# Layer normalisations moved from GpSimd to VectorE, and adjacent partitions for the stacked parts of queries and keys

## The edit

The normalisation of `post_b` and `post_c` runs on VectorE for every kind of job. The same passes in the same order now stand in VectorE's list, and VectorE increments `turn_ready`. `quant_a`, which runs on VectorE behind them, no longer waits for that semaphore. The lengths in `Plan` change with it (1.75 us for a normalisation, 3.2 us with gain and shift, in place of 1.5 and 4.0 us on GpSimd), and one constant of a query or wide key move (0.35 to 0.3 us), so all lists are laid out anew. Apart from that, part `j` of a half of the stack goes to the eight adjacent partitions from `64 * hb + 8 * j` on, in place of every sixth partition from `64 * hb + j` on; queries and keys alike, so that the products are of the same pairs.

```diff
--- before.py
+++ after.py
@@ -455,7 +455,7 @@
             return ("SP",)
         if task in ("local", "mix") and not x.att.local:
             return ("NONE",)
-        if task in ("q_split", "k_split", "root", "post_c") or (task == "post_b" and x.post != "tail"):
+        if task in ("q_split", "k_split", "root"):
             return ("POOL",)
         if task in ("k_evac", "v_evac", "o_copy", "turn_evac", "back_evac", "gelu"):
             return ("ACT",)
@@ -534,15 +534,13 @@
             return len(heads) * (S - x.job.att.first_q[k]) / 1200.0 + 0.17
         if engine == "DVE":
             return {"post_a": {"norm": 2.0, "mlp": 3.4}.get(x.post, 2.7) if task == "post_a" else 0.0,
-                    "post_b": 6.0,
+                    "post_b": {"twice": 3.2, "tail": 6.0}.get(x.post, 1.75) if task == "post_b" else 0.0,
                     "q_evac": 0.8, "rq_evac": 2.3, "rk_evac": 2.3, "split": 0.6, "share": 0.7, "mix": 0.7, "quant_a": 1.8,
-                    "quant_b": 9.5}[task]
+                    "quant_b": 9.5, "post_c": 1.75}[task]
         if engine == "ACT":
             short = {"k_evac": 0.33, "v_evac": 0.26} if task in ("k_evac", "v_evac") and not x.att.wide else {}
             return short.get(task, 2.0 if task == "gelu" else 0.6)
         if engine == "POOL":
-            if task in ("post_b", "post_c"):
-                return 4.0 if task == "post_b" and x.post == "twice" else 1.5
             return 2.8 if task == "root" else 1.3 if task == "k_split" and not x.att.wide else 3.8
         return 0.0
 
@@ -674,7 +672,7 @@
                 moves = task in ("q_move", "k_move")
                 n = 1 if moves else 2 if x.job.att.wide else 4
                 free[engine] = at + 0.06 * n
-                queue = max(queue, free[engine]) + (0.1 if not moves else 0.35 if task == "q_move" or x.att.wide else 0.08)
+                queue = max(queue, free[engine]) + (0.1 if not moves else 0.3 if task == "q_move" or x.att.wide else 0.08)
                 end = queue + 1.7
             elif engine == "NONE":
                 end = at
@@ -1004,8 +1002,8 @@
             quant_no, gelu_no = numbered("DVE", "quant_b"), numbered("ACT", "gelu")
             gelus = [item[1] for item in plan.order["ACT"] if item[0] == "gelu"]
             turned_no = {}
-            for item in plan.order["POOL"]:
-                if item[0] in ("post_b", "post_c"):
+            for item in plan.order["DVE"]:
+                if item[0] == "post_c" or (item[0] == "post_b" and item[1].post != "tail"):
                     turned_no[item[1]] = len(turned_no) + 1
             turn_before = {j: atts[j.a - 1] if j.a else None for j in atts}
             groups_of = {}
@@ -1491,7 +1489,6 @@
                                                            op0=ALU.mult, op1=ALU.add).then_inc(free, 1)
                         elif task == "quant_a":
                             u = job.u
-                            dve.wait_ge(turn_ready, turned_no[plan.before[job]])
                             n = plan.roots[job, 0]
                             me.mark(nc.vector.tensor_tensor(flat(hres[:, u]), flat(xt[:, u]), flat(xt[:, u]), ALU.mult))
                             me.wait()
@@ -1534,11 +1531,22 @@
                             measure(job, 1 if job.kind == "quantized" else 0, to[:, u])
                         elif task == "post_b":
                             u = job.u
-                            normalise(job, 0, yt[:, u], yt[:, u])
-                            gain_shift(yt[:, u], "g3", "b3")
-                            me.mark(nc.vector.tensor_tensor(flat(yt[:, u]), flat(yt[:, u]), flat(xt[:, u]), ALU.add))
-                            me.wait()
-                            measure(job, 1, yt[:, u])
+                            part = 1 if job.kind == "quantized" else 0
+                            src = {"norm": xt, "inner": hres, "inner2": hres}.get(job.post, yt)
+                            to = xt if job.post in ("std", "mlp") else yt
+                            normalise(job, part, to[:, u], src[:, u])
+                            if job.post == "twice":
+                                gain_shift(yt[:, u], "g2", "b2")
+                            if job.post == "tail":
+                                gain_shift(yt[:, u], "g3", "b3")
+                                me.mark(nc.vector.tensor_tensor(flat(yt[:, u]), flat(yt[:, u]), flat(xt[:, u]), ALU.add))
+                                me.wait()
+                                measure(job, 1, yt[:, u])
+                            else:
+                                dve.sem_inc(turn_ready, 1)
+                        elif task == "post_c":
+                            normalise(job, 1, xt[:, job.u], yt[:, job.u])
+                            dve.sem_inc(turn_ready, 1)
 
                 @block.gpsimd
                 def _(pool):
@@ -1601,28 +1609,9 @@
                             me.mark(nc.gpsimd.tensor_scalar(t, t, -0.5, 1.5, ALU.mult, ALU.add))
                             me.wait()
                             nc.gpsimd.tensor_tensor(y, y, t, ALU.mult).then_inc(root_done, 1)
-                        elif task in ("post_b", "post_c"):
-                            u = job.u
-                            part = 1 if job.kind == "quantized" or task == "post_c" else 0
-                            src = {"norm": xt, "inner": hres, "inner2": hres}.get(job.post, yt)
-                            out = xt if job.post in ("std", "mlp") or task == "post_c" else yt
-                            pool.wait_ge(root_done, plan.roots[job, part] + 1)
-                            for t in range(QT):
-                                me.mark(nc.gpsimd.tensor_scalar(out[:, u, t, :], src[:, u, t, :], mean_var[:, u, t, 0:1],
-                                                                roots[:, u, t:t + 1], ALU.subtract, ALU.mult))
-                            me.wait()
-                            if job.post == "twice":
-                                for term, op in (("g2", ALU.mult), ("b2", ALU.add)):
-                                    me.mark(nc.gpsimd.tensor_tensor(yt[:, u], yt[:, u], col(term).unsqueeze(1)
-                                                                    .to_broadcast([P, QT, D]), op))
-                                    me.wait()
-                            pool.sem_inc(turn_ready, 1)
 
                 @block.sync
                 def _(sp):
-                    def part_rows(j, hb):
-                        return slice(64 * hb + j, 64 * hb + NB * (DH - 1) + j + 1, NB)
-
                     def slot_free(job, before):
 
                         if before[job]:
@@ -1633,15 +1622,17 @@
                         if task == "q_move":
                             i = item[2]
                             j, hb = divmod(i, 2)
+                            lo = 64 * hb + DH * j
                             if i == 0:
                                 sp.wait_ge(q_split, split_no["q_split"][job])
                                 slot_free(job, before_q)
-                            sp.dma_start(q_stack[part_rows(j, hb), job.a % Q_SLOTS, :, :],
+                            sp.dma_start(q_stack[lo:lo + DH, job.a % Q_SLOTS, :, :],
                                          q_parts[64 * hb:64 * hb + 64, (0, 0, 0, 1, 1, 2)[j], :])\
                                 .then_inc(q_moved[job.a % Q_SLOTS], 16)
                         elif task == "k_move":
                             i, nk = item[2], job.att.nk
                             j, hb = divmod(i, 2)
+                            lo = 64 * hb + DH * j
                             ks, _ = k_side(job)
                             if i == 0:
                                 sp.wait_ge(k_split, split_no["k_split"][job])
@@ -1652,7 +1643,7 @@
                                         sp.dma_start(ks[at:at + 3, :, 0:nk],
                                                      src.unsqueeze(1).to_broadcast([3, H // 2, nk]))\
                                             .then_inc(k_moved(job), 16)
-                            sp.dma_start(ks[part_rows(j, hb), :, 0:nk],
+                            sp.dma_start(ks[lo:lo + DH, :, 0:nk],
                                          k_parts[64 * hb:64 * hb + 64, (0, 1, 2, 0, 1, 0)[j], 0:nk])\
                                 .then_inc(k_moved(job), 16)
                         elif task == "rows_evac":
```

## The computation

```python
def _layernorm(x, axis=-1, eps=1e-05):
    m = jnp.mean(x, axis=axis, keepdims=True)
    v = jnp.var(x, axis=axis, keepdims=True)
    return (x - m) / jnp.sqrt(v + eps)
...
    x = _layernorm(x + _L0_attn_ref(x, L0_attn_Wq, L0_attn_bq, L0_attn_Wk, L0_attn_bk, L0_attn_Wv, L0_attn_bv, L0_attn_Wo, L0_attn_bo), axis=-1)
...
    x = _layernorm(x + _L0_ffn_ref(x, L0_ffn_w_int8, L0_ffn_weight_scale, L0_ffn_bias), axis=-1)
    x = _layernorm(x + _L1_attn_ref(x, L1_attn_Wq, L1_attn_bq, L1_attn_Wk, L1_attn_bk, L1_attn_Wv, L1_attn_bv, L1_attn_Wo, L1_attn_bo), axis=-1)
...
    x = _layernorm(x + _L3_ffn_ref(x, L3_ffn_ws1, L3_ffn_bs1, L3_ffn_ws2, L3_ffn_bs2, L3_ffn_We1, L3_ffn_Be1, L3_ffn_We2, L3_ffn_Be2, L3_ffn_Wr, L3_ffn_br), axis=-1)
    return x
```

## Where the time went without the edit

| what | value |
|---|---|
| time, median of 3 runs | 2784.54 us (2778.22 to 2786.43) |
| the profiled execution: its time, its span | 2784.54 us, 2782.7 us |
| mean granted TensorE clock | 0.841 of full speed |
| TensorE matmuls busy | 2163.9 us (78%) |
| VectorE busy | 1555.2 us (56%) |
| ScalarE busy | 1193.5 us (43%) |
| GpSimd busy | 827.9 us (30%) |
| DMA queue q1, share of 16 engines | 13.8% |

### One profiled run, no edit

One profiled execution on the slowest core, in us unless ns is written; L12 is line 12 of the kernel. 1 busy time (PEld: TensorE's weight loads), 2 busy tenths in 40 slices (PEclk: granted clock), 3 DMA queues, 4 the chain that ended last, 5 costly groups with the idle time before them and its releaser, 6 DMA issues. The chain is left out here.

```text
span 2782.7 us, 44083 instructions
## 1 busy us (share of the span) xinstructions
PE 2163.9 (78%) x15402; PEld 1093.8 (39%) x15402; DVE 1555.2 (56%) x3362; ACT 1193.5 (43%) x2185; POOL 827.9 (30%) x1061
## 2 busy tenths in 40 slices
PE   2699999965899986648999887529687773768888
PEld 1133455433233433624554443228522221335556
DVE  4588766465787531435665543234567772436665
ACT  0277766541377642213665764314232211433333
POOL 4212132267321130442223224143236673210000
PEclk9599999886699995767999988659798875779899
DMA  3300111100101100611111000028500001111111
GB/s 115 112 24 25 33 35 33 29 13 23 34 26 28 28 14 1 207 59 43 35 32 37 19 18 15 12 91 287 165 0 1 0 1 26 29 46 54 53 61 46
DMA packets 106846, 133.01 MB, mean 48 GB/s; under 512 B 26006, under 2 KB 90326, under 8 KB 105987
## 3 DMA queue, kind: packets, MB, share of 16 engines
q1 hardware_dynamic: 101556, 115.32, 13.8%
q0 software_dynamic: 3776, 7.79, 0.8%
q10 hardware_dynamic: 1296, 7.08, 0.7%
HBM read 70.65 MB, written 13.49 MB: 30 GB/s over the span
## 5 line engine op out<-in xcount | busy, mean ns | idle before, releaser
L1328 ACT ACTIVATE probs<-psE 128x512 f32<-128x512 f32 (+2 forms) x1248 | 698.2, 583 | 390.0 <-PE psE L1167 215.9
L1452 DVE TENSOR_REDUCE maxima<-psM 128x2 f32<-128x1024 f32 (+4 forms) x640 | 679.1, 1082 | 329.5 <-PE psM L1144 137.3
L1167 PE MATMUL psE<-q_stack,k_stack 53*128 53x512 bf16 (+3 forms) x1152 | 369.4, 357 | 36.7 <-ACT probs L1328 26.9
L1144 PE MATMUL psM<-k_stack,q_stack 51*128 51x512 bf16 (+3 forms) x1280 | 353.9, 347 | 32.7 <-DVE maxima L1452 17.6
L1593 POOL TENSOR_SCALAR pool_t<-mean_var 128x4 f32<-128x4 f32 x60 | 14.7, 245 | 891.8 <-DVE mean_var L1389 885.8
L2307 DVE SCALAR_TENSOR_TENSOR hres<-psM,gates,hres 128x128 f32<-128x128 f32 x512 | 144.2, 345 | 83.8 <-PE psM L2241 82.9
L1167 PEld LDWEIGHTS psE<-q_stack,k_stack 53*128 53x128 bf16 x1152 | 98.6, 94 | 219.1 <-ACT probs L1328 132.6
L1144 PEld LDWEIGHTS psM<-k_stack,q_stack 51*128 51x128 bf16 x1280 | 100.7, 96 | 202.1 <-issue 115.1
L2241 PEld LDWEIGHTS psM<-values,probs 128*128 128x128 f32 x1024 | 137.7, 196 | 60.0 <-issue 59.6
L1187 PE MATMUL psB<-probs,values 128*32 128x256 f32 (+3 forms) x1696 | 153.2, 433 | 2.5 <-ACT probs L1328 1.5
L1079 PE MATMUL psM<-masks_bf,ident_bf 64*128 64x128 bf16 (+2 forms) x832 | 148.8, 260 | 5.6 <-DMA k_stack<-k_parts 5.6
(11 more groups left out here) (416 smaller groups left out, 3698.4 us busy)
## 6 DMA issues: line engine op xcount, KB each, us to landing
q_stack<-q_parts SPq DMA_DIRECT2D x432, 64.0 KB
values<-experts_dram SPq DMA_DIRECT2D x40, 514.0 KB, 4.5
values<-experts_dram SPq DMA_DIRECT2D x32, 512.0 KB, 3.3
k_stack<-k_parts SPq DMA_DIRECT2D x192, 64.0 KB
hid<-experts_dram SPq DMA_DIRECT2D x15, 514.0 KB
work<-experts_dram SPq DMA_DIRECT2D x15, 514.0 KB, 5.1
pack<-pack_dram SPq DMA_DIRECT2D x1, 4647.0 KB
work<-sorted SPq DMA_DIRECT2D x70, 65.0 KB, 3.3
```

Of the source, the lines that this page charges most:

```text
L1144: out, len(heads), keys, lo, max_mask(c, t), lambda i, to, start, stop: nc.tensor.matmul(to, q_stack[lo:lo + R_MAX, job.a % Q_SLOTS, pair_ ...
L1167: lambda h, to, start, stop: nc.tensor.matmul(to, ks[lo:lo + R_END, pairs[h], k * P:k * P + c.kn], q_stack[lo:lo + R_END, job.a % Q_SLOTS, ...
L1328: nc.scalar.activation(probs[0:c.kn, m % 2, heads[0]:heads[-1] + 1, q0:S], psE[0:c.kn, n % 2, 0:len(heads) * (S - q0)].rearrange("p (h q) ...
L1452: nc.vector.tensor_reduce(top, psM[:, at:at + len(banks), 0:per * keys].rearrange("p b (h k) -> p b h k", h=per), AX_X, ALU.max, negate=Tr ...
```

## Timing with the edit

The edit cost 0.64% of the run time.

The changed kernel takes 2793.74 us in the median of 8 runs (2787.64 to 2808.04) beside 2779.49 us for the kernel before in 8 runs. The ratio is 1.0064, with a 95% interval of 1.0035 to 1.0093: slower, by 18 us by the ratio and by 14 us by the two medians, where 24 us faster than the measured time of before was forecast.

What follows compares the result with a forecast made beforehand. TensorE, with stalls from its in-order list, was taken to set the pace. Terms of -40 us, -5 us for placing and +15 us given back made 30 us less: 2755 us predicted, between 2715 and 2800.

Steps and rivals of the forecast that it cites:

- the term of the moves: Moves into the stacks: number, bytes and 607 ns of issue each stay; adjacent destination partitions were costed at nothing.
- the strongest case for the other side: VectorE's root waits delay half of 52 maxima by 2 us, adjacent moves slow: 52 us added, 2806 us; slower 0.18.
- the better placing: TensorE's turns, in lists laid out anew, stand nearer to when they can run: 5 us less.
- the shorter chain: Normalisation on VectorE lets each turn start 1.8 us sooner; over TensorE's 22 waits for GpSimd at most 40 us less.
- What VectorE gives back: VectorE takes on 71 us, extra passes and root waits, so score maxima come later: 15 us, about a third of the gain.

## Review

### Why the prediction had the wrong sign

**The main cause.** The change made the kernel slower because the moves into the stacks go to eight adjacent partitions in place of every sixth one, and a series of such moves runs slower. That alone, with every engine's list of work unchanged, took the kernel from 2777.24 to 2819.54 us (ratio 1.0132, 1.0078 to 1.0186). All of the rest of the change, with the partitions left as they were, took it to 2745.51 us (0.9855, 0.9804 to 0.9906). In the opening series of back-to-back moves of 64 KB a packet took 118 ns in place of 53 ns, a move some 1.0 us in place of the 0.65 us in which one is issued, and the first score product of the kernel with only that change started at 85.73 us in place of 77.16 us. Over the kernel the queue's packets took 18.4% of the DMA engines' time after the change, 13.8% before, for the same number and the same bytes. TensorE's two waits for the end of such a series were each 8.4 us longer, 17 of the 30 us by which the profiled spans with and without that change alone differ; most of the rest lies in the second attention segment, where TensorE's matmuls ran at a granted clock of 0.84 in place of 0.86, and whether that followed from the moves is open.

**The step that failed** was the term of the moves. The prediction held that moves of the same number, the same bytes and the same 607 ns of issue cost nothing more, and set it at 0 us. The trace of the kernel before could not settle that, as it has no move to adjacent partitions in a series, but it did show how tight the margin was: the series ran at some 100 GB/s, just the rate at which 65.5 KB are issued each 0.65 us, and TensorE stood 14.0 us for its end. The term measured 42 us on the old lists (2819.54 less 2777.24; 37 us by the ratio) and 48 us on the new (2793.74 less 2745.51; 58 us by the ratios). Slower moves to adjacent partitions were named in the strongest case for the other side, which added 52 us; but VectorE's waits of 2 us in half of 52 places make up all of the 52, so the moves had no price there either.

The Trainium skill, "SBUF — State Buffer", section "Door 1: The DMA port swizzle", states that the DMA bandwidth depends on how many of 16 ports the partitions reach, and that bits 2 to 4 and bit 6 of the partition's number choose the port. By that rule eight adjacent partitions from a multiple of eight on reach two ports, every second of sixteen reaches four, and every sixth from 0 to 42 reaches seven. With the page's 27.2 GB/s for each port, an estimate is 54 GB/s for two ports and 109 for four. The long series are near it: they ran at 60 to 70 GB/s with adjacent partitions, somewhat above the estimate, and with every second and every sixth at some 100 GB/s, where the issue was the limit. Two moves by themselves did not show it: their packets took 55 ns with adjacent partitions and without, and each adjacent move was through in 0.6 us, about 110 GB/s or twice the estimate. By the rule neighbouring moves of the series also reach different ports, so it gives the slow rate only if they write one after the other, which no trace here shows. So the ports are a likely cause of the slow series, argued and not shown; what was shown is that adjacent destinations make the series slow. Whether moves to the same 64 partitions hinder their neighbours is open too: with the key moves' two halves swapped the kernel took 2808.05 us (1.0101, 1.0053 to 1.0149), no better than the changed kernel, but that swap left every move with a neighbour in its own half.

**TensorE's waits for the normalised rows.** The prediction took 40 us off them for the faster engine, and 5 us for the better placing. They fell from 90 us to 39 us in the changed kernel and to 42 us with the partitions left alone, so as to the waits that step held. But 10 us of it came back as TensorE's waits for a buffer that VectorE, now busier, freed later. Their worth in time did not follow from them either: with the normalisations on VectorE, the old partitions, and 0.35 us for a move in the cost model that lays out the lists (the change made it 0.3), the waits fell by 46 us and the time by 19 us (2781.16 to 2761.86 us, 0.9933, 0.9907 to 0.9958).

**Whether it was the engine at all.** With the normalisations left on GpSimd and only their measured length told to the cost model that lays out the lists (3.3 us in place of 1.5 us), the kernel took 2762.9 us (0.9948, 0.9924 to 0.9972), though 77 us of the 90 us of waits were still there. That is as much as the move to VectorE brings with the old 0.35 us for a DMA move, within the intervals. The prediction booked 40 us of the gain to the shorter chain and 5 us to the placing; the chain's 1.8 us for each normalisation has no gain of its own that these runs can show.

**What VectorE gives back.** The prediction set 15 us. VectorE's busy time rose by 68 us (71 and some 6 us were forecast), its waits for the root came to 30 us in the changed kernel, and the net of all but the partitions was still -32 us by the medians against the -30 us forecast. That part of the sum was met, but only 19 of the 32 us are left with 0.35 us for a DMA move in the cost model (2761.86 us, 0.9907 to 0.9958, beside 2745.51 us, 0.9804 to 0.9906, with 0.3 us), which the prediction did not speak of, and the measured lengths on GpSimd brought 14 us without any change of engine. So the agreement is in part luck of the placing.

### What to carry to other kernels

Where a DMA's destination changes only its partitions, look first at whether its series already runs at the rate of issue and whether something waits for its end; "same bytes, same packets" says nothing about its rate, and the share of time that the queue's packets take is the number that shows it. Spread the few partitions of a small transfer: here a step of two between them was enough in place of a step of six. And before work is moved to a faster engine to shorten an in-order list's waits, tell the cost model that lays out the lists the measured length on the old engine: here that gave as much as the move with the same 0.35 us for a DMA move.

### What the runs showed of the hardware that was not expected

- 64 KB moves within SBUF to eight adjacent partitions ran at 60 to 70 GB/s in a series of 22, with 118 ns for a packet; to every second or every sixth partition at some 100 GB/s, with 53 ns. Two moves alone had 55 ns a packet with either destination, and the first 2 us of the adjacent series still ran at 79 to 110 GB/s. Why the first moves are spared stays open.
- Shifting the alternation of the two halves of the partitions by one move within such a series made no difference (984 packets in 16 us at 47.4% of the engines, beside 1016 packets at 46.7%). A series without neighbours in the same half was not run.
- With every second and every sixth partition the queue's packets took the same 14.1% and TensorE waited as long for the moves, yet the profiled spans differed by 10.1 us: TensorE's matmuls were busy 2185.7 us at a granted clock of 0.840 beside 2174.4 us at 0.845. Differences of 0.4% between such kernels are no measure of their moves.
- Lists of the same tasks, laid out with a constant of 0.3 or 0.35 us, gave 32 and 19 us less than before at the same work; the intervals of the two ratios meet at 0.9906 and 0.9907. An effect of that size needs the lists held fixed before it is put down to a change.
